# A quantised feed-forward pass: its first scale computed before the block boundary, its second pass begun tile by tile, and unread products on TensorE

## What was changed

The scale's tiles and semaphores are allocated outside both blocks. The first scale, its inverse, the rounding addition of chunk 0 (now on VectorE) and the load of ScalarE's silu table move to the end of the attention block. GpSimd clears the padding rows of the hidden tile chunk by chunk, and adds the constant for chunk c + 2 after a product instead of ahead of one. In the second pass the first chunk goes tile by tile through the addition, the two clamps and TensorE, the second chunk in two halves, and the rest in whole chunks, with the additions begun one chunk earlier. TensorE is also given products whose results are never read: 5 and 6 of them around the last turns of the attention, 1 and 4 around the first scale, 4 at the start of the feed-forward block, and 18, 3 and 6 between the passes.

```diff
@@ -708,6 +720,11 @@
 
                         pe.wait_ge(S["x2_ready"], at(b, 1, 1))
                         turn_tokens(bank, x2, S["x2T_done"])
+
+                    def unread(n):
+
+                        for _ in range(n):
+                            mm(rg[:, 0, :], wgt[:, 0, 0:P], wgt[:, 0, 0:512])
 
                     def head(ring):
 
@@ -1126,11 +1143,22 @@
                         pe.wait_ge(S["h2_ready"], at(B[14], 1, 1))
                         project_wo(B[15], 0)
                         pe.wait_ge(S["squared"], at(B[15], 2, 2))
+                        unread(5)
                         turn_x2(B[14], 1)
+                        unread(6)
                         pe.wait_ge(S["x2T_copied"], at(B[14], 1, 1))
                         turn_x2(B[15], 1)
 
                     schedule(pe, head, tick, tail)
+
+                    pe.wait_ge(F["constants"], 2)
+                    pe.wait_ge(S["osum_read"], 2 * NB)
+                    pe.wait_ge(F["top_ready"], 1)
+                    nc.tensor.transpose(osum[0:1, 0, 0:P], top[:, 0:1], ident[:]).then_inc(F["top_turned"], 1)
+                    unread(1)
+                    pe.wait_ge(F["top_found"], 1)
+                    mm(osum[:, 1, 0:1], row[:], lead[:, 0:1]).then_inc(F["top_spread"], 1)
+                    unread(4)
 
                 @block.scalar
                 def _(act):
...
@@ -1449,6 +1477,9 @@
                         copy_x2(B[15], 1)
 
                     schedule(act, head, tick, tail)
+
+                    act.wait_ge(F["constants"], 2)
+                    nc.scalar.activation(first[:], magic[:], ACT.Silu)
 
                 @block.vector
                 def _(ve):
@@ -1865,6 +1896,21 @@
 
                     schedule(ve, head, tick, tail, chain, 2 * NK + 3 + NG * 3)
 
+                    ve.wait_ge(S["amax_ready"], NB)
+                    nc.vector.tensor_reduce(top[:, 0:1], amx[:], AX.X, ALU.max).then_inc(F["top_ready"], 1)
+                    ve.wait_ge(F["top_turned"], 1)
+                    nc.vector.tensor_reduce(lead[:, 0:1], osum[0:1, 0, 0:P], AX.X, ALU.max).then_inc(F["top_found"], 1)
+                    ve.wait_ge(F["top_spread"], 1)
+                    nc.vector.tensor_scalar(scl[:, 0:1], osum[:, 1, 0:1], sig[:, 0:1], 1.0 / QMAX, ALU.mult, ALU.mult
+                                            ).then_inc(F["chain"], 1)
+                    ve.wait_ge(F["chain"], 1)
+                    nc.vector.reciprocal(inv[:, 0:1], scl[:, 0:1]).then_inc(F["inverse_ready"], 1)
+                    ve.wait_ge(F["inverse_ready"], 1)
+                    ve.wait_ge(S["x2T_copied"], CH // L)
+                    nc.vector.tensor_scalar(x2t[:, :, 0:CH], x2t[:, :, 0:CH], inv[:, 0:1], MAGIC, ALU.mult, ALU.add
+                                            ).then_inc(F["x_magic"], 1)
+                    nc.vector.tensor_scalar(sga[:], sgu[:], scl[:, 0:1], None, ALU.mult).then_inc(F["scale_ready"], 1)
...
@@ -2178,35 +2216,33 @@
             with nc.Block() as block:
                 @block.gpsimd
                 def _(pool):
-                    nc.gpsimd.memset(magic[:], MAGIC).then_inc(F["constants"], 1)
-                    nc.gpsimd.memset(row[:], 1.0).then_inc(F["constants"], 1)
-                    pool.wait_ge(F["constants"], 2)
-                    nc.gpsimd.memset(hid[ROWS[-1]:P, NI - 1, :], 0.0).then_inc(F["constants"], 1)
-
-                    def magic_of(c):
+                    nc.gpsimd.memset(hid[ROWS[-1]:P, NI - 1, cols(0)], 0.0).then_inc(F["constants"], 1)
+
+                    def round_x(c):
                         v = x2t[:, :, cols(c)]
                         nc.gpsimd.tensor_scalar(v, v, inv[:, 0:1], MAGIC, ALU.mult, ALU.add).then_inc(F["x_magic"], 1)
 
+                    pool.wait_ge(F["x_magic"], 2)
                     pool.wait_ge(F["constants"], 3)
-                    pool.wait_ge(F["inverse_ready"], 1)
                     for c in range(NC):
-                        if 0 < c < NC - 1:
-                            magic_of(c + 1)
                         for t in range(1, NI, 2):
                             r = ROWS[t]
                             pool.wait_ge(F["ups_ready"], of(c, t))
                             nc.gpsimd.tensor_tensor(hid[0:r, t, cols(c)], ups[0:r, t // 2, :],
                                                     sil[0:r, t % 3, :], ALU.mult).then_inc(F["odd_ready"], 1)
+                            if c < NC - 1 and t == 3:
+                                made(pool, c, 3)
+                                nc.gpsimd.memset(hid[ROWS[-1]:P, NI - 1, cols(c + 1)], 0.0).then_inc(F["constants"], 1)
+                                pool.wait_ge(F["constants"], 4 + c)
+                            if c < NC - 2 and t == 1:
+                                round_x(c + 2)
 
                 @block.scalar
                 def _(act):
-                    act.wait_ge(F["constants"], 2)
-                    nc.scalar.activation(ups[:, 0, 0:1], magic[:], ACT.Silu)
                     act.wait_ge(F["inverse_ready"], 1)
-                    for c in range(2):
-                        v = x2t[:, :, cols(c)]
-                        nc.scalar.activation(v, v, ACT.Identity, bias=magic[:], scale=inv[:, 0:1]
-                                             ).then_inc(F["x_magic"], 1)
+                    v = x2t[:, :, cols(1)]
+                    nc.scalar.activation(v, v, ACT.Identity, bias=magic[:], scale=inv[:, 0:1]
+                                         ).then_inc(F["x_magic"], 1)
                     act.wait_ge(F["scale_ready"], 1)
                     for c in range(NC):
                         for t in range(NI):
...
@@ -2236,36 +2272,25 @@
                         last.then_inc(F["scaled"], 1)
 
                     act.wait_ge(F["inverse_ready"], 2)
-                    hid_magic(hid[:, 0:NI // 2, cols(0)], F["hid_halved"])
-                    hid_magic(hid[:, NI // 2:NI, cols(0)], F["hid_magic"])
-                    hid_magic(hid[:, :, cols(1)], F["hid_magic"])
+                    for t in range(1, NI):
+                        hid_magic(hid[:, t, cols(0)], F["tile_magic"])
+                    for a in HALVES:
+                        hid_magic(hid[:, a:a + NI // 2, cols(1)], F["tile_magic"])
+                    hid_magic(hid[:, :, cols(2)], F["rest_magic"])
                     act.wait_ge(F["scale_ready"], 2)
                     for c in range(NC):
-                        if c + 2 < NC:
-                            hid_magic(hid[:, :, cols(c + 2)], F["hid_magic"])
                         scale_down(c)
+                        if c + 3 < NC:
+                            hid_magic(hid[:, :, cols(c + 3)], F["rest_magic"])
 
                 @block.vector
                 def _(ve):
-                    done = [0]
+                    done = [1]
 
                     def link(ins):
                         done[0] += 1
                         ins.then_inc(F["chain"], 1)
                         ve.wait_ge(F["chain"], done[0])
-
-                    def scale_of(j):
-
-                        ve.wait_ge(F["top_turned"], j + 1)
-                        nc.vector.tensor_reduce(lead[:, j:j + 1], turned, AX.X, ALU.max).then_inc(F["top_found"], 1)
-                        ve.wait_ge(F["top_spread"], j + 1)
-                        link(nc.vector.tensor_scalar(scl[:, j:j + 1], spread, sig[:, j:j + 1],
-                                                     1.0 / QMAX, ALU.mult, ALU.mult))
-                        nc.vector.reciprocal(inv[:, j:j + 1], scl[:, j:j + 1]).then_inc(F["inverse_ready"], 1)
-
-                    nc.vector.tensor_reduce(top[:, 0:1], amx[:], AX.X, ALU.max).then_inc(F["top_ready"], 1)
-                    scale_of(0)
-                    nc.vector.tensor_scalar(sga[:], sgu[:], scl[:, 0:1], None, ALU.mult).then_inc(F["scale_ready"], 1)
 
                     def quantise(c):
                         ve.wait_ge(F["x_magic"], c + 1)
...
@@ -2303,23 +2328,45 @@
                     largest(NC - 1, 1)
                     ve.wait_ge(F["hid_max"], 2 * NC)
                     nc.vector.tensor_reduce(top[:, 1:2], hmx[:], AX.XY, ALU.max).then_inc(F["top_ready"], 1)
-                    scale_of(1)
+                    ve.wait_ge(F["top_turned"], 2)
+                    nc.vector.tensor_reduce(lead[:, 1:2], turned, AX.X, ALU.max).then_inc(F["top_found"], 1)
+                    ve.wait_ge(F["top_spread"], 2)
+                    link(nc.vector.tensor_scalar(scl[:, 1:2], spread, sig[:, 1:2], 1.0 / QMAX, ALU.mult, ALU.mult))
+                    nc.vector.reciprocal(inv[:, 1:2], scl[:, 1:2]).then_inc(F["inverse_ready"], 1)
+
+                    def clamped(v, h, n):
+                        nc.vector.tensor_scalar(h, v, MAGIC - QMAX - 1.0, MAGIC, ALU.max, ALU.subtract
+                                                ).then_inc(F["tile_floor"], 1)
+                        ve.wait_ge(F["tile_floor"], n)
```

(112 more changed lines are left out.)

## The computation

```python
h = L0_tok(x, ...)
h = h + L0_attn(layernorm(h), ...)
h = h + L0_ffn(layernorm(h), ...)

def act_fake_quant(x, clip_factor):        # one scale for the whole tensor
    scale = sigmoid(clip_factor) * max(abs(x)) / 127
    return clip(round(x / scale), -128, 127) * scale

def L0_ffn(x, clip_x, clip_down, w_gate, w_up, w_down):   # x 4096 x 256, hidden width 704
    xq = act_fake_quant(x, clip_x)
    gate = einsum('bsh,ih->bsi', xq, weight_fake_quant(w_gate))
    up   = einsum('bsh,ih->bsi', xq, weight_fake_quant(w_up))
    h = act_fake_quant(silu(gate) * up, clip_down)
    return einsum('bsi,hi->bsh', h, weight_fake_quant(w_down))
```

## Where the time went without the edit

| what | value |
|---|---|
| time, median of 3 runs | 683.89 us (682.65 to 685.26) |
| the profiled execution | 682.8 us, span 681.0 us |
| busy share of the span | PE 88%, DVE 79%, POOL 66%, ACT 57% |
| TensorE's granted clock, 560 to 566 us | 0.84 of full |
| the same, 566 to 572 us and 572 to 578 us | 0.50 and 0.52 |
| the same, 578 to 588 us | 1.00 |
| the same, 636 to 642 us and 648 to 654 us | 0.50 and 1.00 |
| busy in 600 to 606 us (first pass, of 6.00 us) | DVE 5.96, PE 5.35, ACT 5.06, POOL 4.33 |
| end of the last hidden maximum | 632.9 us |

### One profiled run, no edit

How to read it: one execution, slowest core, us unless ns; L and a number is a source line. 1 busy time by engine, 2 the same in 40 slices (tenths; PEclk the granted TensorE clock), 3 DMA queues, 4 the chain that set the end, 5 groups by cost and what they waited for, 6 DMA issues and landing times. The chain is left out here.

```text
span 681.0 us, 14226 instructions
## 1 busy us (share of the span) xinstructions
PE 601.2 (88%) x4490; PEld 368.4 (54%) x4490; DVE 538.4 (79%) x987; ACT 386.5 (57%) x729; POOL 447.5 (66%) x539
## 2 busy tenths in 40 slices
PE   5276889999999999999999999999988965888396
PEld 3153646566766666665767666666653632322143
DVE  2877587878879797888888797988876754899685
ACT  1541446555655656555656656565654645788593
POOL 6225377787887878796888878787876773676000
PEclk9669799999999999999999999999999995899599
DMA  8417255453726263444527162534347000000024
GB/s 237 124 37 180 94 94 145 105 147 72 176 61 171 79 139 124 93 149 99 153 64 185 54 162 88 128 124 93 116 72 188 2 1 0 2 0 1 0 93 155
DMA packets 95462, 68.23 MB, mean 100 GB/s; under 512 B 5056, under 2 KB 95168, under 8 KB 95424
## 3 DMA queue, kind: packets, MB, share of 16 engines
q1 hardware_dynamic: 95424, 67.75, 38.2%
HBM read 38.11 MB, written 29.36 MB: 99 GB/s over the span
## 5 line engine op out<-in xcount | busy, mean ns | idle before, releaser
L1529 DVE TENSOR_REDUCE nm<-rg 128x2 f32<-128x512 f32 x256 | 165.1, 684 | 20.2 <-PE rg L490 18.5
L1170 ACT ACTIVATE pr<-ex 128x512 f32<-128x512 f32 x256 | 138.4, 593 | 71.7 <-PE ex L490 69.2
L1926 POOL TENSOR_TENSOR pair<-pr 128x1024 f32<-128x1024 f32 x64 | 151.1, 2361 | 7.6 <-ACT pr L1170 7.5
L490 PE MATMUL rg<-kst,qst 96*128 96x256 bf16 x512 | 92.3, 278 | 8.9 <-DVE nm L1529 6.5
L490 PE MATMUL ex<-qst,kst 98*128 98x256 bf16 x512 | 78.6, 273 | 1.1 <-ACT pr L1170 0.6
L490 PE MATMUL osum<-pr,vs 128*32 128x256 f32 x1024 | 75.3, 388 | 1.6 <-DVE tt L1557 1.6
L490 PEld LDWEIGHTS rg<-kst,qst 96*128 96x128 bf16 x512 | 37.7, 98 | 63.0 <-DVE nm L1529 42.0
L490 PE MATMUL gen<-ewt,ekv 128*128 128x256 f32 x256 | 63.5, 393 | 0.1
L490 PEld LDWEIGHTS ex<-qst,kst 98*128 98x128 bf16 x512 | 45.0, 97 | 24.8 <-issue 11.1
L1569 DVE RECIPROCAL yw<-yw 128x256 f32<-128x256 f32 x32 | 56.1, 1753 | 1.1
L1951 POOL TENSOR_TENSOR spl<-rest,spl 128x512 bf16<-128x512 f32 x32 | 37.1, 1159 | 27.6 <-ACT spl L1233 27.2
(11 more groups left out here) (144 smaller groups left out, 1235.8 us busy)
## 6 DMA issues: line engine op xcount, KB each, us to landing
split_scratch<-spl SPq DMA_DIRECT2D x32, 384.0 KB, 2.9
qst<-split_scratch SPq DMA_DIRECT2D x32, 384.0 KB, 5.5
kst<-split_scratch SPq DMA_DIRECT2D x32, 384.0 KB, 6.9
split_scratch<-spl SPq DMA_DIRECT2D x32, 256.0 KB, 2.8
xts<-in_xt SPq DMA_DIRECT2D x16, 256.0 KB, 2.8
xns<-in_xn SPq DMA_DIRECT2D x16, 256.0 KB, 3.1
split_scratch<-spl SPq DMA_DIRECT2D x32, 128.0 KB, 2.0
out_h<-x2t SPq DMA_DIRECT2D x8, 512.0 KB, 2.9
```

The costliest lines, as they stand in the source:

```text
L490: return nc.tensor.matmul(o, a, b, start=start, stop=stop)
L1170: nc.scalar.activation(pr[:, u % 4, 2 * half:2 * half + 2, :], ex[:, half, :], ACT.Exp, scale=float(FH) ** -0.5).then_inc(S["exp_done"], 1)
L1529: nc.vector.tensor_reduce(nm[:, b[1] % 2, j // 4 % 2, c:c + 2], rg[:, n % 2, :].rearrange("p (s k) -> p s k", s=2), AX.X, ALU.max, negate= ...
L1926: nc.gpsimd.tensor_tensor(ps2[:, m % 2], pr[:, 2 * m % 4], pr[:, 2 * m % 4 + 1], ALU.add).then_inc(S["pair_ready"], 1)
```

## On the chip

The edit saved 0.65% of the run time.

The changed kernel takes 679.03 us in the median of 9 runs (676.76 to 681.72). The kernel before, run beside it, takes 683.89 us in the median of 9 runs; eight of them lie between 681.75 and 685.40, and one took 2734.43 us. The ratio, taken over fast runs alone, is 0.9935, with a 95% interval from 0.992 to 0.995: faster by 0.65%. Between the medians lie 4.9 us. The profiled execution took 678.07 us.

A forecast was written before the change was run, and what follows sets the result against it. Everything was taken to wait for one scale at two hinges, near 567 and 633 us, with VectorE setting the pace between. Gains of 1.4 + 2.0 + 2.7 = 6.1 us off 683.9 gave 677.8 us, 8 chances in 10 between 674.5 and 680.8.

The forecast's parts named there:

- First scale ahead of the boundary: First hinge, near 567 us: with the scale made ahead of the block boundary, its inverse and first quantised chunk come about 1.4 us earlier.
- Unread products ahead of the first pass: First 12 products of the first pass: 5.32 us at half clock, 3.08 at full; up to 2.2 us off, 2.0 counted.
- Second scale and the start of the second pass: Second hinge, near 633 us: first product 4.6 us earlier tile by tile, partly lost to VectorE's work; 2.7 us counted.
- The step that spoke of 24 products taking 8.4 us at the low clock: Second hinge, chunk 0: TensorE's 24 products take 8.39 us with the clock down to 0.66; at full clock 6.2.
- The change leaves the pace of the first pass alone.: Between the hinges: VectorE sets the pace, 5.96 us busy in 600 to 606, and the change doesn't alter it.
- the case for slower: Half-speed unread products delay the second scale over 4 us, GpSimd's clears hold up VectorE: 686 us; slower by over 0.5%: 0.04.
- The sum: Whole kernel: 1.4 + 2.0 + 2.7 = 6.1 us off 683.9, so 677.8 us.

## Looking back

### Why the prediction was right, and where it wasn't

The forecast was 677.8 us, and 679.03 was measured (ratio 0.9935, interval 0.992 to 0.995). The main cause of the gain is twofold, and each part was run alone. Starting the second pass tile by tile takes 3.1 us off the stretch behind the second scale (46.1 to 43.0 us); done alone on the old kernel it took 3.0 us off, and the time fell to 681.26 us. Computing the first scale ahead of the block boundary, with TensorE kept at full clock by unread products, takes 3.4 us off the way from the attention's last maximum to the second scale; with the second pass begun as in the old kernel, the changed kernel took 681.29 us, beside 683.44 for the old one. It would have taken more but for a collision of VectorE with GpSimd.

**First scale ahead of the boundary, 1.4 us.** Right. The inverse came 1.72 us earlier against the last batch maximum, and the first product 1.65. The reduction no longer waits 1.45 us behind its input. Without unread products the scale came 0.30 us later, with the clock at 0.50 in it and not 1.00, so about that much of it is TensorE's clock.

**Unread products ahead of the first pass, 2.0 us.** Right. With all unread products left out the stretch from the first to the second inverse grew from 64.11 to 66.58 us, 2.5 us (0.2 of them in making the second scale), and the granted clock in the 6 us behind the first product was 0.53 (15 products) instead of 1.00 (26 products). The Trainium skill, in "TensorE: Matmul & The Clock Gate", section "What's actually happening", says that throttled is the default state and that activity releases it; the traces agree, with 0.50 granted here at the first products where TensorE had stood idle ahead of them, and 1.00 where it had been fed. Two of the ten runs without unread products took 678.0 and 678.8 us, at a slightly higher mean clock, so the loss may not be in every execution; this stays open, as neither was profiled.

**Second scale and the start of the second pass, 2.7 us.** Right in size: 3.1 us. The step that spoke of 24 products taking 8.4 us at the low clock, and 6.2 at the full one, named something that isn't a cause here. With no unread products the stretch behind the second scale was 42.99 us, with them 42.98, though its first products ran at 0.50 in one and at 1.00 in the other. VectorE makes a tile of chunk 0 in 0.67 us, and then a half of chunk 1 in 2.3 us; TensorE falls behind a little at half clock (its 12 products of chunk 0 end 6.8 us behind the inverse and not 5.3), but catches up while it waits for the first of those halves, until 7.7. The other way round, with the unread products kept and chunk 0 begun in halves, the clock had fallen again by the time the first half was clamped (24 products in 8.48 us), and the stretch was 46.13 us. The 27 products between the passes earn at most 0.2 us, in making the scale. Nor do they always hold the clock: with GpSimd's addition put last, it fell all the same just before TensorE began chunk 1, and the stretch was 43.44 us, 0.4 us longer. So the low clock was free where it fell on chunk 0 and cost a little where it fell on chunk 1.

**"The change leaves the pace of the first pass alone."** This step failed. GpSimd's addition for a later chunk was moved behind its first product of a chunk, and there it runs together with VectorE's second clamp. That clamp then takes 1.23 us instead of 0.43 and the addition 1.56 instead of 1.11, and since VectorE sets the pace, a chunk takes 7.52 us instead of 6.74. Over chunks 3 to 7 2.5 us of the lead are given back. With the addition alone put behind the last product the clamp took 0.43 us, the chunks 6.80, and the kernel 676.85 us, though GpSimd still cleared the padding in each chunk: the clears, which the case for slower had named, were not what held VectorE up. It isn't all loss: the early addition brings chunk 2 forward by 1.4 us, so the place costs 1.4 us between the two scales, and not the 3.1 that four longer chunks suggest. The Trainium skill, in "SBUF — State Buffer", section "Who interferes with whom", says that VectorE in its two-port modes and GpSimd exclude each other, and that "Whoever issues first gets the shared pair for the whole instruction". The clamp's end 0.27 us behind the addition's agrees, and so does that of the long clamp of chunk 2 in the old kernel, 0.28 us behind a product of GpSimd.

**The sum.** The terms gave 6.1 us. The one pair of traces gives 6.46 us from the last batch maximum to the end, by 1.72 + 1.65 + 3.09. That this comes so near to 6.1 is in part luck: the three gains were larger than counted (1.72 for 1.4, 2.3 for 2.0 and 3.09 for 2.7, about 1 us in all), and the lost pace, which the sum put at nothing, took about 1.4 us back. The whole spans of these two traces differ by only 4.8 us, as the attention ended 1.66 us later in the one of the changed kernel. The medians give 4.9, and there the cause of the shortfall isn't shown, as one trace doesn't tell when the attention ends in the median. Seven traces have its end anywhere within 3.4 us, and moving the tiles, the semaphores and two constants alone left the time where it was (683.82 against 683.72 us), so the layout isn't the reason. The first pass at the low clock varies too: three traces with that part untouched have 63.88, 65.44 and 65.76 us, and the trace of the old kernel is the slowest of them. That spread of the old kernel was left out of the sum. Whether it accounts for all of the remaining 1.5 us is open.

The strongest case for slower, a delay of the second scale by unread products at half clock, didn't come: between the passes the clock was 1.00, and the 18 took 4.06 us and were over 0.36 us before the maximum asked for TensorE.

### What to carry to other kernels

Before work is moved to another place in an engine's order, look up what the other engines do at that moment. An instruction that grows from 0.43 to 1.23 us without any wait in front of it may be waiting inside; here the neighbour ends just before it does. Unread products paid here where TensorE set the pace behind the pause, and where they reached nearly up to the first real product; 5 us ahead of it they didn't. Where a slower engine feeds TensorE tile by tile and it waits again soon after, the low clock cost nothing. When two traces are compared, read them from the last common event ahead of the change, so that the spread of the untouched part doesn't enter.

### What the runs showed of the hardware that was not expected

- VectorE and GpSimd slow each other within their instructions. With GpSimd's addition beside it the clamp of 128x1024 bf16 went from 0.43 to 1.23 us, and the addition from 1.11 to 1.56 us. Beside one of GpSimd's products the same clamp took 1.37 us. The maxima (1.74 us) and the products with an operand in PSUM (0.73 us) have the same length beside a busy GpSimd.
- The clock comes back after very different times: 2.8, 5.3, 5.6 and 5.9 us behind the first product in four traces that ran it from 0.50, with TensorE busy for all but 0.04 us of each stretch. In the two of the old first pass with 5.3 and 5.9 us it also fell to 0.50 again near 590 us, for 3.4 us. In the three traces of that pass the stretch between the scales differs by up to 1.9 us, and it is shortest where the clock came back first and didn't fall again. That the clock is the cause of the whole difference wasn't tried.
- The conversion of half a chunk, three tiles, takes as long as that of a whole one. From the groups of the changed kernel, by form:

```profile
L2367 DVE TENSOR_SCALAR x2t<-hid 128x3072 bf16<-128x3072 f32 x6 | 10.5, 1752 | 0.0
...
L2338 DVE TENSOR_SCALAR x2t<-hid 128x1536 bf16<-128x1536 f32 x2 | 3.5, 1748 | 0.5 <-ACT hid L2263 0.5
L2338 DVE TENSOR_SCALAR x2t<-hid 128x512 bf16<-128x512 f32 x6 | 2.5, 421 | 0.0
```

Three single tiles would be 1.26 us, by the third row. The cause of this wasn't tried, and chunk 1 pays for it twice, by 0.49 us each.
